# Three groups of indirect scatters without the wait between groups

**Profiler page.** How to read it: one execution, slowest core, us unless ns; L and a number is a source line. 1 busy time by engine, 2 the same in 40 slices (tenths; PEclk the granted TensorE clock), 3 DMA queues, 4 the chain that set the end, 5 groups by cost and what they waited for, 6 DMA issues and landing times. The chain is left out here.

```text
span 2687.7 us, 73730 instructions
## 1 busy us (share of the span) xinstructions
PE 2309.5 (86%) x27120; PEld 1533.0 (57%) x27120; DVE 1853.2 (69%) x4635; ACT 1560.5 (58%) x3824; POOL 1538.9 (57%) x3168
## 2 busy tenths in 40 slices
PE   8799999999999999999859834599999998788693
PEld 5445555545555555547538633477777777665582
DVE  6588888888888888874636573377777776476356
ACT  5577777777777777762423221466666665455231
POOL 3357777777777777777545546444455444246452
PEclk9889999999999999999879955799999999689897
DMA  6911111111121111103447463211111111552556
GB/s 219 265 28 38 38 38 38 39 38 38 38 66 38 38 38 38 39 20 119 166 132 233 140 221 114 87 46 49 34 39 50 46 42 33 180 182 94 144 151 225
DMA packets 188706, 243.51 MB, mean 91 GB/s; under 512 B 41672, under 2 KB 144981, under 8 KB 187456
## 3 DMA queue, kind: packets, MB, share of 16 engines
q1 hardware_dynamic: 161824, 182.08, 22.6%
q0 software_dynamic: 19872, 50.41, 5.4%
q10 hardware_dynamic: 6656, 6.31, 0.8%
HBM read 136.08 MB, written 106.50 MB: 90 GB/s over the span
## 5 line engine op out<-in xcount | busy, mean ns | idle before, releaser
L724 DVE TENSOR_REDUCE at_mn<-at_S 128x1 f32<-128x1024 f32 (+4 forms) x704 | 612.1, 880 | 154.3 <-PE at_S L823 149.8
L658 ACT ACTIVATE at_E<-at_S,at_mn 128x1024 f32<-128x1024 f32 (+4 forms) x704 | 597.1, 850 | 200.5 <-DVE at_mn L724 198.0
L865 PE MATMUL at_pcs<-at_E,at_c 128*32 128x256 f32 (+1 forms) x4864 | 434.1, 346 | 0.0
L823 PE MATMUL at_S<-am_sk,am_sq 96*128 96x512 bf16 (+3 forms) x1152 | 333.0, 353 | 28.6 <-ACT at_E L658 23.6
L597 POOL TENSOR_TENSOR at_kvo<-am_kh,am_vh 128x256 f32<-128x256 f32 x512 | 304.2, 629 | 0.0
L865 PEld LDWEIGHTS at_pcs<-at_E,at_c 128*32 128x32 f32 x4864 | 186.5, 109 | 87.0 <-issue 81.4
L1334 POOL DMA_INDIRECT expert_out<-m_ysb,m_dst x158 | 155.7, 985 | 135.4 <-issue 69.8
L582 POOL TENSOR_TENSOR at_half<-at_half 128x128 f32<-128x128 f32 (+4 forms) x640 | 186.2, 291 | 50.1
L865 PE MATMUL at_pcs<-at_Tt,at_c 128*32 128x128 f32 x1024 | 209.3, 287 | 0.0
L648 ACT ACTIVATE at_Tt<-at_S,at_mn 128x192 f32<-128x192 f32 x512 | 173.9, 427 | 45.6 <-DVE at_mn L714 45.4
L823 PEld LDWEIGHTS at_S<-am_sk,am_sq 96*128 96x128 bf16 x1152 | 78.5, 97 | 203.1 <-issue 115.6
(11 more groups left out here) (392 smaller groups left out, 5575.7 us busy)
## 6 DMA issues: line engine op xcount, KB each, us to landing
m_xg<-expert_rows SPq DMA_DIRECT2D x158, 129.0 KB
am_sq<-q_parts SPq DMA_DIRECT2D x192, 64.0 KB, 2.3
am_sk<-k_parts SPq DMA_DIRECT2D x192, 64.0 KB, 2.2
memory_rows<-m_blank SPq DMA_DIRECT2D x16, 516.0 KB
gl_hx<-memory_rows SPq DMA_DIRECT2D x32, 258.0 KB, 4.0
m_wgu<-in_f_wgu SPq DMA_DIRECT2D x2, 4096.0 KB
rt_yin<-expert_out SPq DMA_DIRECT2D x7, 1024.0 KB, 11.6
fn_yin<-expert_out SPq DMA_DIRECT2D x7, 1024.0 KB, 8.3
```

The lines of the kernel that those rows point to most:

```text
L658: nc.scalar.activation(E[:, at:at + w], S[v % NS_B][:, 0:w], ACT.Exp, bias=mn[:, q, s, 1 + j:2 + j], scale=-1.0, accum_out=rs[:, q, s, 1 + ...
L724: nc.vector.tensor_reduce(mn[:, q, s, 1 + j:2 + j], S[v % NS_B][:, 0:w], AX.X, ALU.min).then_inc(s_mn, 1)
L823: ins = nc.tensor.matmul(S[v % NS_B][:, c:c + cw], sq[:, u, t * P:(t + 1) * P], sk[:, u, c0 + c:c0 + c + cw], start=True, stop=True)
L865: ins = nc.tensor.matmul(pcs[j * R:(j + 1) * R, cols[0]:cols[1]].rearrange("p (b c) -> p b c", c=P), lhsT, rhs, start=(n, j) not in touche ...
```

**Old kernel.**

- time, median of 3 runs: 2689.39 us (2688.36 to 2691.15)
- the profiled execution: time, span: 2689.39 us, 2687.7 us
- granted TensorE clock, mean: 0.924
- TensorE, busy: 2309.5 us (86%)
- VectorE, busy: 1853.2 us (69%)
- ScalarE, busy: 1560.5 us (58%)
- GpSimd, busy: 1538.9 us (57%)
- scatters of the first expert phase: first starts at 1291.2 us, last at 1393.4
- scatters of the routing phase: 1580.1 to 1684.6
- scatters of the second expert phase: 2406.1 to 2504.5

**Computes.**

```python
def _moe(x, gate_w, w_gate, w_up, w_down, ws_gate, ws_up, ws_down):      # 16 experts, twice
    shared = jax.nn.silu(x @ ws_gate) * (x @ ws_up) @ ws_down
    scores = jax.nn.sigmoid(x @ gate_w.T)
    topk_w, topk_idx = jax.lax.top_k(scores, 2)
    ...
    route = jnp.zeros((T, E)).at[jnp.arange(T)[:, None], topk_idx].set(topk_w)
    eo = jnp.einsum('etm,emh->eth', jax.nn.silu(g) * u, w_down)
    return jnp.einsum('te,eth->th', route, eo) + shared

probs = jax.nn.softmax(x @ w_gate, -1)                                   # 4 memories, once
rw, sel = jax.lax.top_k(probs, 2)
tx, trunc, sorted_idx, mask = _transform(x, routing_mask, sel)           # tokens by memory, 1024 each at most
```

**Patch.** In both phase functions, GpSimd no longer waits, before the second and each later group of eight scatters, until all scatters of the groups before have landed. The count on `sent` stays, and so do the waits of SyncE for its total.

```diff
@@ -1322,8 +1322,6 @@
                     pool.wait_ge(s_hn, (n + 1 - K) * G)
                 pool.wait_ge(s_e2, n + 1)
                 pool.wait_ge(s_slot, n + 1)
-                if n:
-                    pool.wait_ge(sent, n * G * TOPK * 16)
                 for t in range(n * G, (n + 1) * G):
                     for j in range(TOPK):
                         pool.indirect_dma_start(out=xs, out_offset=bass.IndirectOffsetOnAxis(ap=slot[:, t, j:j + 1], axis=0),
```

**Predicted.** The prediction took GpSimd's scatters and landing waits to set the pace where the change acts. Of at most 49 us, 15 + 12 + 10 = 37 us would reach the end: 2689.4 - 37 = 2652 us, between 2642 and 2668.

**Outcome.** Slower: a run takes 0.79% more time than it did.

The changed kernel takes 2708.43 us (median; 2706.64 to 2717.12) against 2689.11 us before: ratio 1.0079, 95% interval 1.0061 to 1.0095, about 19 us slower. The profiled execution of the changed kernel has a span of 2722.6 us, 35 us over the one before, so it shows the loss nearly doubled.

What follows compares the result with a forecast made beforehand.

Steps and rivals of the forecast that it cites:

- set most of the pace of the three phases: Where the change acts, GpSimd was said to set the pace, issuing 64 indirect row scatters in each of three phases.
- the waits between groups: GpSimd's pauses at group boundaries until earlier scatters landed: 21.2, 15.6 and 17.9 us, 54.7 us in all, to be removed.
- the pauses (37 us of them on the path): Of at most 49 us saved, 15, 12 and 10 us (both expert phases, router) were to reach the end.
- nothing is added: Claimed no new cost: the tile scattered from is not rewritten, and the last wait, on the total, stays with the reader.
- GpSimd had always been behind the slots: In the expert phases, scatters were said always to trail the slots, so spacing closes up: 15 of 19 and 12 of 13.8 us.
- The strongest way to a slower time: Software queue: 64 outstanding scatters beside weight loads cause stalls and backlog, giving back 49 us and some 10 more; slower: 0.03.
- an old pause of 2.3 us: Drains of 2.3 to 2.6 us after eight scatters were read as evidence against a growing backlog.

**Why the prediction was wrong.**

**What was right.** In the kernel before, GpSimd's scatters did set most of the pace of the three phases, the waits between groups were 54.7 us of its time, and all of that wait left the profile.

**The step that failed.** The forecast took away the pauses (37 us of them on the path) and left the times at which VectorE writes the slots where they were. It said that nothing is added, and that GpSimd had always been behind the slots, so its scatters would close up. But the slots moved. The slots of the last group in the second expert phase were written 84.5 us after the phase's start before, and 109.2 us after it once the waits were gone; in the first expert phase 82.8 and 106.0 us. So the term that the forecast had put at nothing, waiting for slots, grew by 69.3 us, against 54.7 us of waits taken out: GpSimd's idle time for both went up from 73.0 us (54.7 for landings, 18.3 for slots) to 87.6 us (all for slots). Nor was GpSimd always behind the slots before: the second group's slots of the second expert phase were written at 2419.2 us, and the first group's scatters had ended at 2416.1.

**The main cause.** A dense run of indirect scatters from GpSimd, one every 1.27 us, holds up the completions of TensorE, and the slots of the next group need TensorE's. In the kernel before, runs had 8 scatters and TensorE's signals (by which it tells the other engines that its matmuls are done) were at most 4.1 us late. Without the waits two groups ran together, and in runs of 16 the signals came up to 13.5 us late, after the run had ended. GpSimd then ran out of slots, which ended the run: it paused anyway, for up to 8.8 us where the old pauses were mostly 2.3. What shows it:

- With no wait for landings but 2.3 us of other work on GpSimd between groups, the kernel took 2698.49 us against 2698.41 for the kernel before (ratio 1.0000, 0.9988 to 1.0012): the whole loss is gone, though no landing is awaited. Signals were up to 5.0 us late.
- With a wait that lags one group, which bounds the unawaited scatters at 16 but makes no pause, the kernel was as slow as with none: ratio 1.0102 (1.0080 to 1.0125), signals up to 13.7 us late.
- With a small instruction (0.25 us) ahead of each scatter, one scatter every 1.5 us and no waits, no signal was over 2.9 us late and the kernel was faster than before: ratio 0.9968 (0.9952 to 0.9984).
- With the waits before every 4 scatters no signal was over 0.91 us late, but the pauses summed to 123 us and the kernel took 2755.5 us against 2698.4 (one run).

**Where the loss lies.** The three stretches with scatters are 5.9, 6.4 and 13.8 us longer in the profiled execution, 26 of its 35 us. Together they take 398.2 us before, 424.4 without the waits and 424.1 with the lagging wait, but 399.6 with 2.3 us of other work between groups and 394.7 with 0.25 us ahead of each scatter: they are long in the kernels whose signals are over 10 us late. Of the remaining 9 us the runs show no cause. The two kernels without the long hold, on another chip, also have 7 to 8 us more there than the kernel before, and the profiled execution of the changed kernel was about 16 us slower than the median. The loss in the expert phases is more than the scatters' own: the padding stores can start only when the last slots are counted. In the first expert phase they were issued from 1389.1 to 1401.5 us, and the gather of the sorted rows began at 1405.8, 8.3 us after the last scatter was issued. In the kernel before it began 2.4 us after it. With the waits removed in the routing phase alone the kernel lost 0.18% (0.03 to 0.33), about 5 us, and its routing phase took 149.0 us against 143.2.

**The strongest way to a slower time** had been named as a software queue that grows without the waits, with 2699 us. Its direction came true, its mechanism did not. Without the waits the queue grew no longer: in a run of 16 scatters the last signal packet of each started 2.04 to 2.06 us after its issue began (one 2.81), for the sixteenth as for the first, and in a run of 8 of the kernel before 2.05 to 2.16 us. Some scatters take longer, the first eight of a phase above all, up to 7.5 us before and 7.7 after; but the median of each phase is 2.05 or 2.06 us in both kernels, and 64 scatters in one unbroken row, in another run, stayed at 2.03 to 2.48 us. So an old pause of 2.3 us was the end of one scatter, not a backlog; the forecast had read that rightly. The Trainium skill, "DMA: Bandwidth & Descriptors", section "Anatomy of one DMA — SWDGE (gpsimd) path", puts the fixed cost of a DMA at about 2 us and most of it at the receipt of the write. The total agrees; of the shares this trace shows that the first data packet starts 1.53 us after the issue begins, so much of the 2 us lies ahead of the data.

**The bytes are not it.** With scatters of 32 instead of 1032 bytes a row, TensorE's signals were still 13.6 us late. The Trainium skill, "SBUF — State Buffer", section "Who interferes with whom", says that a DMA never contends with a compute engine, as their ports are separate. For the data moved these runs agree: 1/32 of the bytes changed nothing. The same section says that TensorE and ScalarE never wait on anyone. In these runs ScalarE's signals were not over 0.3 us late beside the runs of 16, but TensorE's completions were up to 13.5 us late beside GpSimd's issuing; whether a port has a part in it no run shows.

**What stays open.** Whether TensorE's matmuls are late or only their signals: the records give the matmuls their usual ends, but those are modelled, and nobody else saw the results earlier. And what in the issuing holds it: the descriptors that GpSimd writes, or the 16 increments that each scatter sends; every run here had both.

**What to carry to other kernels.**

A wait on the path can be paying for something else: before a pause is removed from a dense stream, ask which engine does its work in the pause, and whether what feeds the stream (here the slots) comes through that engine. When GpSimd issues many indirect DMAs beside a chain that runs through TensorE, break the stream or thin it out; 0.25 us of other work ahead of each scatter cost less here than a 2.3 us wait after every eighth. And when the releaser named for a wait makes no sense, set the end of the producer beside the arrival of its signal.

**What the runs showed of the hardware.**

- Indirect scatters of 128 rows issued every 1.27 us held TensorE's completion signals up to 13.7 us; at one every 1.5 us, in runs of up to 56, at most 2.9 us. With runs of 8 and a break of 2.3 us behind each the latest of a phase was 3.5 to 5.0 us late, with runs of 4 at most 0.91 us. In one run of 16, the first late signal came 8.6 us into it (at 2464.0, the run having begun at 2455.4). Without the waits ScalarE's signals were not over 0.3 us late, VectorE's not over 0.8; with the wait that lags one group a VectorE signal near the end of the second expert phase, beside a run of 16, was at least 2.7 us late.
- An indirect scatter occupies GpSimd for 0.96 us whether a row has 32 or 1032 bytes, and the last signal packet of one of 1032 bytes a row starts 2.05 us after the issue begins (median), in runs of 8 with a wait behind them as in runs of 16 without. The first ones of a phase took up to 7.7 us.
